# A last down tile packed on 96 partitions and 128 columns for the decode, with a new order of the work on all engines

## The edit

The last down tile, 48 partitions of 256 columns, is laid out for the decode as 128 columns: its first half on partitions 0 to 47 and its second half on partitions 64 to 111. Chunk 3 becomes 1120 columns wide instead of 1248. Once decoded and split, one transfer (`MOVE`) brings the second half of both parts to partitions 0 to 47, and the product `D` of that tile waits for it, once for each of r = 0 and 1. The lists of all five engines are written anew; of them a few lines are shown.

```diff
 CHUNKS = ((("A", 0, GU_HALF),), (("C", 0, 4 * D),), (("A", GU_HALF, GU_HALF),),
-          (("A", 2 * GU_HALF, N_GU0 - 2 * GU_HALF), ("C", 4 * D, 2 * D)))
+          (("A", 2 * GU_HALF, N_GU0 - 2 * GU_HALF), ("C", 4 * D, D + P)))
...
     "sp": """
...
-        LOAD:gu1_0 LOAD:gu1_2 LOAD:gu1_5 LOAD:gu1_1 LOAD:wo1 LOAD:dn1_2 ROPE LOAD:gu1_6 LOAD:gu1_3 LOAD:gu1_4
...
+        NM:0:0 IDX:3 NM:0:1 STK:1:0 STK:1:1 STK:1:2 STK:1:3 NM:1:0 LOAD:dn1_2 LOAD:dn1_0 NM:1:1 LOAD:dn1_3 LOAD:gu1_0
+        LOAD:gu1_1 MOVE:0:0 LOAD:gu1_6 LOAD:gu1_2 LOAD:gu1_5 LOAD:gu1_3 LOAD:dn1_4 LOAD:gu1_4 LOAD:dn1_6 LOAD:dn1_5
...
     "pe": """
...
-        G:1:3 TR:0 ST:1:3 PV:1:0 STM:1:3 OT:0 D:1:0 PV:1:1 ST:1:4 ST:1:5 STM:1:4 STM:1:5 G:0:4 D:1:1 G:0:5 PV:1:2
-        ST:1:6 ST:1:7 STM:1:6 STM:1:7 D:1:2 D:1:3 PROJ:0 D:0:4 D:0:5 PV:1:3 TR:1 G:1:4 OT:1 G:1:5 X:2 PROJ:1 QK:2
...
+        G:1:3 TR:0 ST:1:4 PV:1:0 STM:1:4 D:1:0 D:1:1 ST:1:5 ST:1:6 PV:1:1 STM:1:5 STM:1:6 G:0:4 G:0:5 OT:0 ST:1:7 PV:1:2
+        STM:1:7 D:1:2 D:1:3 PROJ:0 D:0:4 D:0:5 PV:1:3 TR:1 G:1:4 OT:1 X:2 G:1:5 PROJ:1 QK:2 G:2:0 D:1:4 D:1:5 WARM:8
...
+                elif kind == "MOVE":
+
+                    chunk_ready(sp, N_CHUNKS - 1)
+                    at = (T0 - 1) * D
+                    whole = wC[:, :, :].bitcast(F32)
+                    sp.dma_start(whole[0:T0_LAST, :, at + P:at + D], whole[UP_AT:LAST_WIDE, :, at:at + P]).then_inc(short_moved, 16)
...
                     if r < B:
                         chunk_ready(pe, CHUNK_OF_D[j])
+                        if j == T0 - 1:
+                            pe.wait_ge(short_moved, 16)
...
+    short = idx_dn[0:T0_LAST, (T0 - 1) * D:].copy()
+    idx_dn = np.ascontiguousarray(idx_dn[:, 0:T0 * D - P])
+    idx_dn[:, (T0 - 1) * D:] = 0
+    idx_dn[0:T0_LAST, (T0 - 1) * D:], idx_dn[UP_AT:LAST_WIDE, (T0 - 1) * D:] = short[:, 0:P], short[:, P:]
```

More of the change, by code:

```diff
@@ L110 @@
     "sp": """
-        IDX:0 LUT XL:0 XL:1 LOAD:qk0 IDX:1 MASKS LOAD:qkv1 LOAD:v0 IDX:2 LOAD:wo0 IDX:3 STK:0:0 STK:0:1 STK:0:2 STK:0:3
-        NM:0:0 NM:0:1 STK:1:0 STK:1:1 STK:1:2 STK:1:3 LOAD:dn1_1 LOAD:dn1_0 NM:1:0 NM:1:1 LOAD:dn1_3
-        LOAD:gu1_0 LOAD:gu1_2 LOAD:gu1_5 LOAD:gu1_1 LOAD:wo1 LOAD:dn1_2 ROPE LOAD:gu1_6 LOAD:gu1_3 LOAD:gu1_4
-        LOAD:dn1_5 LOAD:dn1_4 STK:2:0 KEEP:2 STK:2:1 SPREAD:2:0 STK:2:2 STK:2:3 NM:2:0 SPREAD:2:1 NM:2:1 STK:3:0
-        SPREAD:2:2 LOAD:dn1_6 STK:3:1 STK:3:2 NM:3:0 STK:3:3 KEEP:3 SPREAD:3:0 NM:3:1 SPREAD:3:1 SPREAD:3:2 OUT:2
@@ L116 @@
-        OUT:3
+        IDX:0 LUT XL:0 XL:1 LOAD:qk0 IDX:1 LOAD:v0 LOAD:qkv1 MASKS IDX:2 LOAD:wo0 ROPE STK:0:0 STK:0:1 STK:0:2 STK:0:3
+        NM:0:0 IDX:3 NM:0:1 STK:1:0 STK:1:1 STK:1:2 STK:1:3 NM:1:0 LOAD:dn1_2 LOAD:dn1_0 NM:1:1 LOAD:dn1_3 LOAD:gu1_0
+        LOAD:gu1_1 MOVE:0:0 LOAD:gu1_6 LOAD:gu1_2 LOAD:gu1_5 LOAD:gu1_3 LOAD:dn1_4 LOAD:gu1_4 LOAD:dn1_6 LOAD:dn1_5
+        LOAD:dn1_1 STK:2:0 KEEP:2 STK:2:1 SPREAD:2:0 STK:2:2 STK:2:3 SPREAD:2:1 NM:2:0 NM:2:1 STK:3:0 SPREAD:2:2 STK:3:1
+        STK:3:2 STK:3:3 NM:3:0 KEEP:3 SPREAD:3:0 SPREAD:3:1 SPREAD:3:2 LOAD:wo1 NM:3:1 OUT:2 OUT:3
@@ L117 @@
     """,
     "pe": """
[L119 to L123, removed]
@@ L124 @@
-        V:1 D:0:2 MAX:1:6 MAX:1:7 MXM:1:6 MXM:1:7 G:1:2 ST:1:0 STM:1:0 NM:1:1 D:0:3 ST:1:1 ST:1:2 STM:1:1 STM:1:2
-        G:1:3 TR:0 ST:1:3 PV:1:0 STM:1:3 OT:0 D:1:0 PV:1:1 ST:1:4 ST:1:5 STM:1:4 STM:1:5 G:0:4 D:1:1 G:0:5 PV:1:2
-        ST:1:6 ST:1:7 STM:1:6 STM:1:7 D:1:2 D:1:3 PROJ:0 D:0:4 D:0:5 PV:1:3 TR:1 G:1:4 OT:1 G:1:5 X:2 PROJ:1 QK:2
-        G:2:0 G:2:1 D:1:4 D:1:5 WARM:8 G:2:2 VR:2 G:2:3 G:2:4 CT:2 D:2:0 G:2:5 MAX:2:0 MXM:2:0 MAX:2:1 D:2:1 X:3
-        MXM:2:1 G:2:6 MAX:2:2 MXM:2:2 MAX:2:3 MXM:2:3 D:2:2 NM:2:0 QK:3 MAX:2:4 MXM:2:4 G:2:7 D:2:3 D:2:4 D:2:5
@@ L129 @@
[L129 to L133, removed]
@@ L134 @@
-        ST:3:7 PV:3:2 G:3:8 G:3:9 D:3:5 D:3:6 D:3:7 G:3:10 G:3:11 OT:2 PV:3:3 D:3:8 G:3:12 D:3:9 TR:3 PROJ:2 OT:3
-        G:3:13 D:3:10 PROJ:3 D:3:11 D:3:12 D:3:13
+        WARM:0 WARM:5 WARM:7 WARM:3 X:0 WARM:13 WARM:10 QK:0 X:1 WARM:11 V:0 MAX:0:0 MXM:0:0 MAX:0:1 MXM:0:1 MAX:0:2
+        MXM:0:2 MAX:0:3 MXM:0:3 G:0:0 MAX:0:4 MXM:0:4 MAX:0:5 MXM:0:5 WARM:6 MAX:0:6 MXM:0:6 MAX:0:7 MXM:0:7 WARM:4
+        NM:0:0 WARM:2 NM:0:1 QK:1 ST:0:0 STM:0:0 G:0:1 ST:0:1 STM:0:1 ST:0:2 STM:0:2 ST:0:3 STM:0:3 PV:0:0 ST:0:4
@@ new lines @@
+        STM:0:4 ST:0:5 STM:0:5 PV:0:1 ST:0:6 ST:0:7 STM:0:6 STM:0:7 PV:0:2 MAX:1:0 MXM:1:0 MAX:1:1 MXM:1:1 G:0:2 MAX:1:2
+        MAX:1:3 MXM:1:2 MXM:1:3 G:0:3 D:0:0 NM:1:0 D:0:1 MAX:1:4 MAX:1:5 PV:0:3 MXM:1:4 MXM:1:5 G:1:0 MAX:1:6 MAX:1:7
+        MXM:1:6 MXM:1:7 G:1:1 V:1 D:0:2 ST:1:0 ST:1:1 STM:1:0 STM:1:1 G:1:2 NM:1:1 D:0:3 ST:1:2 ST:1:3 STM:1:2 STM:1:3
+        G:1:3 TR:0 ST:1:4 PV:1:0 STM:1:4 D:1:0 D:1:1 ST:1:5 ST:1:6 PV:1:1 STM:1:5 STM:1:6 G:0:4 G:0:5 OT:0 ST:1:7 PV:1:2
+        STM:1:7 D:1:2 D:1:3 PROJ:0 D:0:4 D:0:5 PV:1:3 TR:1 G:1:4 OT:1 X:2 G:1:5 PROJ:1 QK:2 G:2:0 D:1:4 D:1:5 WARM:8
@@ new lines @@
+        G:2:1 G:2:2 VR:2 G:2:3 CT:2 G:2:4 X:3 G:2:5 MAX:2:0 MXM:2:0 MAX:2:1 MXM:2:1 D:2:0 D:2:1 MAX:2:2 MAX:2:3 MXM:2:2
+        MXM:2:3 G:2:6 D:2:2 NM:2:0 QK:3 MAX:2:4 MXM:2:4 D:2:3 G:2:7 G:2:8 ST:2:0 MAX:2:5 MXM:2:5 D:2:4 ST:2:1 D:2:5
+        MAX:2:6 MAX:2:7 MXM:2:6 MXM:2:7 G:2:9 D:2:6 NM:2:1 G:2:10 ST:2:2 ST:2:3 PV:2:0 D:2:7 ST:2:4 ST:2:5 G:2:11 D:2:8
+        ST:2:6 ST:2:7 PV:2:1 G:2:12 MAX:3:0 MAX:3:1 MXM:3:0 MXM:3:1 G:2:13 D:2:9 MAX:3:2 MAX:3:3 PV:2:2 MXM:3:2 MXM:3:3
+        G:3:0 PV:2:3 MAX:3:4 MAX:3:5 MXM:3:4 MXM:3:5 G:3:1 NM:3:0 D:2:10 D:2:11 VR:3 D:2:12 ST:3:0 ST:3:1 G:3:2 D:2:13
@@ L136 @@
+        CT:3 G:3:3 MAX:3:6 MAX:3:7 MXM:3:6 MXM:3:7 G:3:4 D:3:0 TR:2 G:3:5 G:3:6 NM:3:1 D:3:1 D:3:2 D:3:3 ST:3:2 ST:3:3
+        PV:3:0 G:3:7 G:3:8 ST:3:4 ST:3:5 D:3:4 D:3:5 OT:2 G:3:9 PV:3:1 ST:3:6 ST:3:7 PV:3:2 D:3:6 D:3:7 G:3:10 G:3:11
+        PV:3:3 D:3:8 TR:3 D:3:9 PROJ:2 OT:3 G:3:12 G:3:13 PROJ:3 D:3:10 D:3:11 D:3:12 D:3:13
     """,
     "act": """
-        VALUE:0:0 VALUE:0:1 VALUE:0:2 VALUE:0:3 HI:qk0 VALUE:0:4 X:0 VALUE:0:5 VALUE:0:6 VALUE:0:7 HI:v0 QK:0
-        VALUE:1:0 VALUE:1:1 VALUE:1:2 VALUE:1:3 VALUE:1:4 X:1 VALUE:1:5 V:0 WHI:0 VALUE:1:6 VALUE:1:7 VALUE:2:0
@@ L140 @@
[L140 to L149, removed]
@@ L150 @@
-        H:3:2 G:3:4 NM:3:1 ST:3:2 ST:3:3 H:3:3 G:3:5 PV:3:0 H:3:4 ST:3:4 ST:3:5 G:3:6 G:3:7 H:3:5 PV:3:1 H:3:6
-        ST:3:6 H:3:7 PV:3:2 G:3:8 ST:3:7 G:3:9 H:3:8 G:3:10 OT:2 H:3:9 H:3:10 G:3:11 PV:3:3 G:3:12 H:3:11 OT:3
-        H:3:12 G:3:13 H:3:13
+        VALUE:0:0 VALUE:0:1 VALUE:0:2 VALUE:0:3 VALUE:0:4 HI:qk0 X:0 VALUE:0:5 VALUE:0:6 HI:v0 VALUE:0:7 VALUE:1:0
+        VALUE:1:1 QK:0 X:1 VALUE:1:2 VALUE:1:3 VALUE:1:4 V:0 VALUE:1:5 VALUE:1:6 WHI:0 VALUE:1:7 VALUE:2:0 VALUE:2:1
+        VALUE:2:2 WHI:1 VALUE:2:3 VALUE:2:4 NM:0:0 VALUE:2:5 VALUE:2:6 NM:0:1 QK:1 G:0:0 ST:0:0 VALUE:2:7 ST:0:1 ST:0:2
@@ new lines @@
+        ST:0:3 PV:0:0 G:0:1 ST:0:4 ST:0:5 WHI:2 PV:0:1 ST:0:6 ST:0:7 H:0:0 H:0:1 PV:0:2 VALUE:3:0 VALUE:3:1 G:0:2 NM:1:0
+        G:0:3 HI:wo0 VALUE:3:2 VALUE:3:3 VALUE:3:4 G:1:0 H:0:2 H:0:3 VALUE:3:5 G:1:1 VALUE:3:6 V:1 VALUE:3:7 H:1:0
+        ST:1:0 PV:0:3 ST:1:1 NM:1:1 ST:1:2 ST:1:3 H:1:1 WHI:3 G:1:2 G:1:3 PV:1:0 ST:1:4 H:1:2 HI:qkv1 ST:1:5 ST:1:6
+        H:1:3 G:0:4 PV:1:1 OT:0 H:0:4 G:0:5 HI:dn1_0 PV:1:2 HI:gu1_1 H:0:5 HI:gu1_0 ST:1:7 PV:1:3 HI:gu1_2 HI:gu1_5 OT:1
+        G:1:4 X:2 H:1:4 G:1:5 H:1:5 HI:dn1_1 HI:dn1_4 G:2:0 H:2:0 ROTHI:2 HI:gu1_3 G:2:1 VR:2 LT:2 G:2:2 HI:dn1_2 G:2:3
@@ new lines @@
+        H:2:1 CT:2 H:2:2 HI:dn1_3 X:3 HI:gu1_4 G:2:4 H:2:3 G:2:5 G:2:6 H:2:4 HI:dn1_6 NM:2:0 H:2:5 H:2:6 G:2:7 G:2:8
+        ST:2:0 ST:2:1 HI:dn1_5 ROTHI:3 H:2:7 G:2:9 NM:2:1 H:2:8 HI:gu1_6 G:2:10 ST:2:2 ST:2:3 ST:2:4 ST:2:5 PV:2:0
+        G:2:11 H:2:9 H:2:10 ST:2:6 ST:2:7 G:2:12 G:2:13 PV:2:1 H:2:11 PV:2:2 PV:2:3 G:3:0 NM:3:0 H:2:12 H:2:13 H:3:0
+        G:3:1 VR:3 LT:3 ST:3:0 ST:3:1 G:3:2 H:3:1 CT:3 G:3:3 H:3:2 G:3:4 G:3:5 H:3:3 NM:3:1 H:3:4 G:3:6 HI:wo1 ST:3:2
+        H:3:5 H:3:6 G:3:7 ST:3:3 ST:3:4 ST:3:5 G:3:8 PV:3:0 H:3:7 OT:2 G:3:9 PV:3:1 ST:3:6 ST:3:7 PV:3:2 H:3:8 H:3:9
@@ L153 @@
+        G:3:10 PV:3:3 G:3:11 OT:3 H:3:10 H:3:11 G:3:12 G:3:13 H:3:12 H:3:13
     """,
     "dve": """
[L155 to L167, removed]
+        BIT:0:0 DIFF BIT:0:1 BIT:0:2 BIT:0:3 LNS:0 SELECT:0:0 LNS:1 LNN:0 SELECT:0:1 LO:qk0 X:0 BIT:1:0 SELECT:0:2
@@ new lines @@
+        SELECT:0:3 LO:v0 SELECT:0:4 LNN:1 SELECT:0:5 QK:0 SELECT:0:6 X:1 BIT:1:1 BIT:1:2 SELECT:1:0 SELECT:1:1
+        SELECT:1:2 SELECT:1:3 BIT:1:3 BIT:2:0 MAX:0:0 MAX:0:1 SELECT:1:4 MAX:0:2 SELECT:1:5 MAX:0:3 SELECT:1:6 MAX:0:4
+        MAX:0:5 MAX:0:6 MAX:0:7 BIT:2:1 BIT:2:2 SELECT:2:0 SELECT:2:1 SELECT:2:2 QK:1 SELECT:2:3 SELECT:2:4 BIT:2:3
+        SELECT:2:5 SELECT:2:6 BIT:3:0 BIT:3:1 G:0:0 G:0:1 MAX:1:0 MAX:1:1 BIT:3:2 MAX:1:2 MAX:1:3 G:0:2 SELECT:3:0 G:0:3
+        MAX:1:4 MAX:1:5 SELECT:3:1 MAX:1:6 MAX:1:7 G:1:0 SELECT:3:2 SELECT:3:3 SELECT:3:4 G:1:1 BIT:3:3 SELECT:3:5
@@ new lines @@
```

(10 more changed lines are left out.)

13 lines of the change are left out of this document (8 added, 5 removed).

## What the kernel has to compute

```python
def _ghost_linear(x, idx, lut):
    w = lut[idx]                                # 16 values
    return jnp.einsum('bsh,oh->bso', x, w)
def _L0_ffn_ref(x, lut, gate_idx, up_idx, down_idx):   # HIDDEN 256, INTER 688
    gate = _ghost_linear(x, gate_idx, lut)
    up = _ghost_linear(x, up_idx, lut)
    return _ghost_linear(jax.nn.silu(gate) * up, down_idx, lut)
...
xn = _layernorm(x, axis=-1)
x = x + _L0_attn_ref(xn, L0_attn_W_qkv, L0_attn_W_proj) + _L0_ffn_ref(xn, L0_ffn_lut, L0_ffn_gate_idx, L0_ffn_up_idx, L0_ffn_down_idx)
xn = _layernorm(x, axis=-1)
x = x + _L1_attn_ref(xn, L1_attn_Wq, L1_attn_Wk, L1_attn_Wv, L1_attn_Wo) + _L1_ffn_ref(xn, L1_ffn_gate_w, L1_ffn_w1, L1_ffn_w2, L1_ffn_w3, L1_ffn_sw1, L1_ffn_sw2, L1_ffn_sw3)
```

## The kernel as it stood

| | us |
|---|---|
| median of 3 runs | 217.39 (216.57 to 217.58) |
| the profiled execution | 216.43 |
| its span on the slowest core | 214.7 (all cores: 211.8 to 214.7) |
| TensorE (PE) busy | 185.2 (86%) |
| VectorE (DVE) busy | 156.9 (73%) |
| ScalarE (ACT) busy | 128.7 (60%) |
| GpSimd (POOL) busy | 95.8 (45%) |

### One profiled run, no edit

The page is one execution under the profiler, slowest core; times in us unless marked ns, Lnnn a source line. Parts: engine busy times, 40 slices in busy tenths (PEclk is TensorE's granted clock), DMA queues, the critical chain, the costliest instruction groups (busy, mean ns, idle before and its releaser), DMA issues.

```text
span 214.7 us, 4496 instructions; the slowest of 8 cores (211.8 to 214.7 us)
## 1 busy us (share of the span) xinstructions
PE 185.2 (86%) x1670; PEld 160.8 (75%) x1670; DVE 156.9 (73%) x285; ACT 128.7 (60%) x222; POOL 95.8 (45%) x98
## 2 busy tenths in 40 slices
...
GB/s 129 172 355 22 83 97 104 15 6 68 105 98 27 102 2 50 62 320 297 258 0 10 90 180 108 112 0 30 150 108 16 76 12 108 109 0 3 0 49 49
DMA packets 10744, 19.22 MB, mean 89 GB/s; under 512 B 2372, under 2 KB 4068, under 8 KB 10724
## 3 DMA queue, kind: packets, MB, share of 16 engines
...
## 4 chain that ended last, share of the span: by engine, by line
PE 47%; DVE 20%; issue 6%; SPq 5%; DMA 3%; ACT 1%; DVEq 0%
DVE mx L960 6%; PE gu L566 5%; DVE values L861 5%; PE gu L568 5%; PE gu L567 5%; SPq L485 4%; PE pv L667 4%; PE acc L566 3%; PE acc L567 3%; PE acc L568 3%; DMA stk<-split 3%; PE paira L641 2%; PE pairb L641 2%; DVE th L1002 2%; PE pv L670 2%
## 5 line engine op out<-in xcount | busy, mean ns | idle before, releaser
L861 DVE COPY_PREDICATED values<-bits,values 128x1024 f32<-128x1024 uint16 (+1 forms) x28 | 39.0, 1421 | 0.7
L566 PE MATMUL gu<-xT,wG 128*128 128x256 f32 x112 | 32.9, 294 | 0.4 <-DVE hb L1009 0.4
L568 PE MATMUL gu<-xT,wG 128*128 128x256 f32 x112 | 31.6, 282 | 0.0
L567 PE MATMUL gu<-xT,wG 128*128 128x256 f32 x112 | 31.6, 282 | 0.0
L1045 POOL TENSOR_TENSOR hs<-hb,hs 128x256 fp32r<-128x256 f32 (+1 forms) x18 | 16.5, 918 | 31.3 <-ACT hs L837 31.3
L828 ACT ACTIVATE th<-gu 128x256 f32<-128x256 f32 (+1 forms) x40 | 15.3, 383 | 20.4 <-PE gu L568 20.3
L1073 POOL TENSOR_TENSOR hb<-hb,combB 128x256 f32<-128x256 f32 x22 | 16.5, 755 | 22.9 <-DVE hb L1009 19.0
L837 ACT CAST hs<-hb 128x256 fp32r<-128x256 f32 (+1 forms) x40 | 16.0, 408 | 17.8 <-POOL hb L1073 12.3
L1002 DVE SCALAR_TENSOR_TENSOR th<-th,gu 128x256 f32<-128x256 f32 (+1 forms) x40 | 16.5, 413 | 10.8 <-ACT th L828 10.8
L566 PEld LDWEIGHTS gu<-xT,wG 128*128 128x128 f32 x112 | 21.1, 188 | 1.5 <-DVE hb L1009 1.0
L1032 POOL TENSOR_TENSOR wA<-values,wA 128x1024 fp32r<-128x1024 f32 (+1 forms) x3 | 7.4, 2455 | 32.3 <-ACT wA L770 31.4
...
## 6 DMA issues: line engine op xcount, KB each, us to landing
...
rawG<-w_lin SPq DMA_DIRECT2D x7, 512.0 KB, 9.2
...
combB<-comb_kept SPq DMA_DIRECT2D x4, 512.0 KB, 4.1
...
rawB<-w_lin SPq DMA_DIRECT2D x1, 512.0 KB, 8.3
```

The lines of the kernel that those rows point to most:

```text
L566: pe.matmul(out, lhs(0), rhs(0), start=start, stop=False, **more)
L567: pe.matmul(out, lhs(0), rhs(1), start=False, stop=False, **more)
L568: return pe.matmul(out, lhs(1), rhs(0), start=False, stop=stop, **more)
L861: dve.copy_predicated(value_of(r, kept), bit_of(r, bit), value_of(r, other)).then_inc(select_done, 1)
```

## Timing with the edit

The edit cost 1.5% of the run time.

| | before | after |
|---|---|---|
| median, us | 217.49 (216.57 to 217.86, 4 runs) | 223.95 (220.62 to 227.44, 4 runs) |
| ratio | | 1.0146, 95% interval 1.0089 to 1.0203 |
| profiled execution, us | 216.43 | 220.62 |
| its spans by core, us | 211.8 to 214.7 | 210.6 to 218.9 |
| TensorE busy, slowest core, us | 185.2 | 187.7 |

In two of the four runs of after one die worked at a lower clock than the other; this ratio and those of the experiments leave such runs out, and the other two took 220.62 and 220.81 us. So the change is slower by 1.5%, about 3.2 us. One core of the profiled execution, core 0, had a span of 210.6 us, less than any core of the kernel before in its profiled execution.

The account below looks back on a forecast made before the run. The prediction took VectorE to bound the kernel where the change acts, with TensorE nearly full beside it at a reduced clock. Its sum was 217.4 - 1.2 (decode) - 0.3 (new lists) = 215.9 us, range 213.6 to 218.0 us.

Parts of the forecast that it names:

- The step that the gain rests on: Decode of chunk 3, 128 of 1248 columns fewer: last chunk ready about 1.8 us earlier, 1.2 us reaching the end.
- seven selecting copies: VectorE, decode of chunk 3: 1.7 ns a column, 0.22 us less for each of seven, 1.5 us in all.
- the low part: GpSimd, chunk 3: from 512 to 384 columns, 1.29 to about 0.97 us, 0.3 us at the decode's end.
- two thirds: Share reaching the kernel's end: 1.2 us of about 1.8 us, since TensorE has other work there.
- The strongest way to a slower kernel: Short half's transfer lands behind two loads, TensorE stands 2 to 3 us before the short down product; 218.8 us.
- the term for the new lists: Reordered engine lists: no work removed, no single wait surely removed; a little more clock before 75 us may give 0.3 us.

## Afterwards

### Why the prediction was wrong

I forecast 215.9 us, a gain of 1.5 us; the change lost 3.2 us (ratio 1.0146).

**The main cause of the loss.** On six of eight cores, VectorE's normalisation of the first batch of layer 1, two operations of 128x256, took 4.0 to 4.9 us instead of 0.74 us, because GpSimd had started a block of three low parts of 2.36 us each about when it began; TensorE waited 4.1 us for it on the slowest core. Two of the new lists meet here. That of ScalarE makes the high part of one weight piece (gu1_5) earlier, so that GpSimd finds its input ready just then; that of GpSimd has three low parts in a row at this place, where the old one had done two of them before. With one wait that holds GpSimd until the normalisation is done, and nothing else changed, the same kernel went from 1.0146 (1.0104 when timed again) to 0.9926 of the kernel before. By itself, the early high part put into the old order, with one low part ready, lengthened the two operations together to 2.2 to 2.8 us on all cores, and the time to 1.0044.

**What this wait of VectorE costs beyond itself.** The time is that of the slowest core. From the start of the normalisation to the end the kernel before takes 113.5 to 114.3 us on every core. The new one takes 113.7 us on the core whose two operations took 0.74 us, 116.2 us where they took 2.76 us, and 118.0 to 123.2 us where they took 4.0 to 4.9 us: more than the 3.3 to 4.2 us by which these were longer. In a second trace of the same kernel, three cores of one die had the operations at 0.74 us and spans of 209.0 to 210.7 us; the fourth, with 4.77 us, had 217.2 us, so 2.5 to 4.2 us were lost beyond the 4.0 us. In the first trace every core with 4.0 us or more has a granted clock of 0.83 or less in some ten microseconds between 100 and 130 us, and the one with 0.74 us has 1.00 throughout. How much of that loss is the clock and how much other waits, no run separates.

**The step that the gain rests on: right in its direction, with terms that miss.** I took 1.5 us from seven selecting copies, 0.3 us from the low part, and kept two thirds, 1.2 us. With the packed tile alone in the old lists the copies went from 1720 to 1583 ns, 1.0 us in all, and the low part from 1.29 to 1.02 us, 0.3 us. The price of 1.7 ns a column was too high because it compared means, and a mean holds copies that ran beside GpSimd: one copy of 1248 columns took 1.58 us with GpSimd idle and 1.94 us beside it. From 1.58 us for 1248 columns and 1.43 us for 1120, both with GpSimd idle, it is 1.2 ns a column. The kernel with the packed tile alone took 215.61 us, 0.9918 of the kernel before: 1.8 us, with an interval of 1.1 to 2.5 us. So the copies were priced too high and, unless the true gain lies at the low end of the interval, the share that reaches the end too low; that the sum of 1.2 us lies in this interval is in part luck.

**The strongest way to a slower kernel: the wrong one.** I named the transfer that lands behind two large loads. It took 4.6 to 6.3 us to land on the eight cores, after issues at 83.2 to 86.2 us; on the slowest core it landed at 89.1 us, and the short product started at 91.15 us, released by GpSimd's low part of the hidden tile and not by the transfer.

**The step that failed.** It is the term for the new lists: "I can read no single wait from the rows that they must remove; a little more clock before 75 us may give 0.3 us". I put the new order at a gain of 0.3 us; between the packed tile in the old lists (0.9918) and in the new ones (1.0146) lies a loss of 5.0 us (0.0228 x 217.5), or of 4.0 us from the 1.0104 of the second timing. I asked what waits the lists remove and not which operations they bring together, so VectorE's wait for GpSimd stands in no term. The clock did not rise either: from 25 to 50 us it was 0.73 to 0.80 on the eight cores instead of 0.85 to 0.96, and from 50 to 75 us it was 1.00 on seven of them before already, so that only one had something to win there (0.86 to 1.00). The new places of the filler products (groups of eight products on TensorE whose result nobody reads), put into the old lists with the packed tile, moved the kernel from 0.9918 to 0.9960, with intervals that overlap; in the new lists with gu1_5's high part late, most of them put back gained nothing (1.0079 against 1.0033). With the one wait added, the new lists with the packed tile come to 0.9926, and the old lists with it to 0.9918: the reordering of five engines brings nothing that these runs can measure.

**A half remedy.** Making the high part of gu1_5 late again in the new lists brought the normalisation back to 0.74 us on all cores, but the kernel came to 1.0033 only: GpSimd now idled 2.45 to 3.94 us before its three low parts, and the hidden tiles behind them in its list came later. With the wait on the normalisation it idled 0.92 to 1.72 us there, and the kernel gains. That the longer idle time is what costs the difference is likely, and no run shows it alone.
